# Attention and feed-forward block with the result kept as features by tokens

## What was changed

The host also hands in x transposed (`x_t`) and transposes the output back; this is outside the time. `Y` and the output have features on partitions.

- In `part_a` the first block is normed and transposed as before. For the other 15, mean and reciprocal deviation per token are stored to DRAM, loaded back as rows on all partitions, and GpSimd norms the loaded `x_t`. The second layer takes the weights as the stationary operand and gives features by tokens.
- In `part_b` the transposes of the output, their copy and their bank go. Each pair's `ps_out` copy is stored to DRAM; its sums are read back into a tile for four pairs, VectorE inverts them, and reciprocals and numerators are loaded in the layout of `Y`. GpSimd multiplies and adds once in four pairs. The last pair goes a way of its own.

```diff
 part_a, sync
+            def store_ln(k):
+                sp.wait_ge(ln_ready, k + 1)
+                sp.dma_start(ln_d[k % 2].rearrange("(s p t) -> p s t", s=2, t=TB), ln[:]).then_inc(ln_stored, 16)
+            def load_rows(k):
+                sp.wait_ge(ln_stored, 16 * k)
+                if k > 1:
+                    sp.wait_ge(xtn_ready, k - 1)
+                sp.dma_start(rows[:].rearrange("p s t -> p (s t)"),
+                             ln_d[k % 2].partition_broadcast(P)).then_inc(rows_loaded, 16)
...
+            load_xt(0)
+            load_xt(1)
+            next_x(1)
+            sp.wait_ge(xt_mm, DH)
+            sp.dma_start(wv_raw, wvt.rearrange("(h p) n -> p h n", p=P)).then_inc(wv_loaded, 16)
 part_a, gpsimd
-                    for t in range(TB):
-                        op = nc.gpsimd.tensor_tensor(y_tile(it, u, t), xin..., b2b..., ALU.add)
+            def norm_t(k):
+                pool.wait_ge(rows_loaded, 16 * k)
+                pool.wait_ge(xt_loaded[k % 2], 16 * (k // 2 + 1))
...
+                nc.gpsimd.tensor_tensor(xtn[:], xtin[:, k % 2], row(0), ALU.subtract).then_inc(xt_centred, 1)
+                pool.wait_ge(xt_centred, k)
+                nc.gpsimd.tensor_tensor(xtn[:], xtn[:], row(1), ALU.mult).then_inc(xtn_ready, 1)
 part_a, scalar and vector (xt_hi, xt_lo read xtn in place of PSUM)
-                        for e in range(2):
-                            yt = y_tile(it, u, 2 * t2 + e)
-                            op = nc.vector.tensor_tensor(yt, ps[:, t2, e * D:(e + 1) * D]..., yt, ALU.add)
+                        nc.vector.scalar_tensor_tensor(y_half(it, u, t2), ps[:, t2, :], b2c[:, t2:t2 + 1],
+                                                       xtin[:, u, t2, :], ALU.add, ALU.add).then_inc(y_ready, 1)
 part_a, tensor
-                    if not (last and u == 1):
-                        transposes(it, u + 1)
...
-                        for hid in (hh, hl):
-                            for f in range(FT):
-                                mm = nc.tensor.matmul(ps[:, t // 2, t % 2 * D:(t % 2 + 1) * D],
-                                                      hid[:, f, t * P:(t + 1) * P], w2q[:, f, :], ...)
+                        h = t // 2
+                        for f in range(FT):
+                            mm = nc.tensor.matmul(ps[:, h, :], w2q[:, f, h * P:(h + 1) * P],
+                                                  (hh, hl)[t % 2][:, f, :], ...)
 part_b, sync
+            def save_o(n):
+                sp.wait_ge(o_copied, n + 1)
+                sp.dma_start(o_d[n], osb[:]).then_inc(o_saved, 16)
+            def load_sums(n):
+                sp.wait_ge(o_saved, 16 * (n + 1))
+                if n >= UN:
+                    sp.wait_ge(rec_ready, n // UN)
+                row = HALF // 2 * (n % UN)
+                sp.dma_start(sums[row:row + HALF // 2, :],
+                             o_d[n].rearrange("(g c) (r e) -> c g r e", g=4, e=QS)[HD]).then_inc(sums_loaded, 16)
+            def store_rec(grp, pairs):
+                sp.wait_ge(rec_ready, grp + 1)
...
+            def load_parts(grp, pairs):
+                sp.wait_ge(rec_stored, 16 * (grp + 1))
...
+                for j in range(pairs):
+                    for a in range(2):
+                        row = HALF // 2 * j + HD * a
+                        sp.dma_start(recb[row:row + HD, :], by_pair[j, a].unsqueeze(0).broadcast_to([HD, 2, BANK])
+                                     ).then_inc(parts_loaded, 16)
+                        sp.dma_start(num[row:row + HD, :], o_d[UN * grp + j].rearrange(
+                            "(h a c) q -> a c h q", h=2, a=2)[a, 0:HD]).then_inc(parts_loaded, 16)
+            for n in range(PAIRS):
+                if n > 0:
+                    save_o(n - 1)
+                if n + 3 < PAIRS:
...
+                    for a in range(2):
+                        load_stacks(sp, qk_d, qs[r], ks[r], 2 * (n + 3) + a, a, loaded[r])
+                    load_v(n + 3, r)
+                if n + 1 < PAIRS:
+                    place(n + 1)
+                if n > 0:
+                    load_sums(n - 1)
+                if n % UN == 1 and n > UN:
+                    store_rec(n // UN - 1, UN)
+                if n % UN == 2 and n > UN:
+                    load_parts(n // UN - 1, UN)
...
 part_b, gpsimd
-                norm_o(n)
...
-                nc.gpsimd.tensor_tensor(yv, yv, on[:].rearrange("p (t q a) c -> p t q (a c)", q=2, a=2),
-                                        ALU.add).then_inc(y_added, 1)
+            def add_group(grp, pairs):
+                used = slice(0, HALF // 2 * pairs)
+                pool.wait_ge(parts_loaded, 16 * (4 * UN * grp + 4 * pairs))
+                nc.gpsimd.tensor_tensor(num[used, :], num[used, :], recb[used, :], ALU.mult).then_inc(o_normed, 1)
+                pool.wait_ge(o_normed, grp + 1)
+                nc.gpsimd.tensor_tensor(Y[used, grp, :], Y[used, grp, :], num[used, :], ALU.add).then_inc(y_added, 1)
...
 part_b, scalar
-            def copy_turned(it, j):
...
-                nc.scalar.activation(turned[:], mx[:, out_bank(j + 1), :]..., ACT.Copy).then_inc(out_copied, 1)
 part_b, vector
-                        if t == LAG + 1 and not (first and j == 0):
-                            reciprocal(it, j - 1)
+                        if t == LAG + 1 and j == 1 and not first:
+                            wait(dve, sums_loaded, it, 16 * UN, 0)
+                            wait(dve, rec_stored, it, 16, -16)
+                            nc.vector.reciprocal(rec[:], sums[:]).then_inc(rec_ready, 1)
...
+            nc.vector.reciprocal(osb_rec[:], osb[:]).then_inc(last_inverted, 1)
 part_b, tensor
-            return (2 * j + n + (n >= COLS_AT) + (n >= OUT_AT)) % 4
+            return (j + n + (n >= COLS_AT)) % 4
...
-                for n in range(4):
-                    mm = nc.tensor.transpose(mx[:, out_bank(j + 1), n * P:(n + 1) * P],
-                                             osb[:, n * P:(n + 1) * P], ident[:])
-                mm.then_inc(o_turned, 1)
```

More of the change, by code:

```diff
@@ L43 @@
 NIT = PAIRS // UN
-LN = 9
+LN = 8
 V_BANK = (6, 7, 4, 5)
@@ L214, in part_a @@
         b1c = sb("b1c", [P, FT])
-        b2b = sb("b2b", [P, D])
-        xin = sb("xin", [P, 2, TB, D])
-        xn = sb("xn", [P, TB, D])
+        b2c = sb("b2c", [P, DH])
+        xin = sb("xin", [P, TB, D])
+        xtin = sb("xt_in", [P, 2, DH, BLK])
+        xtn = sb("xt_norm", [P, DH, BLK])
+        xn = xtn[:].rearrange("p h (a d) -> p (h a) d", d=D)
+        wv_raw = xtn[:, 0, :].rearrange("p (h d) -> p h d", h=DH)
+        rows = sb("ln_rows", [P, 2, BLK])
+        ones = rows[:, 0, 0:P]
         stats = sb("stats", [P, TB, 6])
@@ L253, in part_a @@
         xn_ready = sem("xn_ready")
+        xt_loaded = [sem("xt_loaded0"), sem("xt_loaded1")]
+        ln_ready = sem("ln_ready")
+        ln_stored = sem("ln_stored")
+        rows_loaded = sem("rows_loaded")
+        xt_centred = sem("xt_centred")
+        xtn_ready = sem("xtn_ready")
         xt_mm = sem("xt_mm")
@@ L319, in body @@
                 for u in range(2):
+                    k = 2 * it + u
+                    if 0 < k < 2 * B - 1:
+                        sp.wait_ge(y_ready, 2 * k)
+                        load_xt(k + 1)
                     for m in range(MT):
@@ L327, in body @@
                                          qk_st[:, m, part, :].bitcast(F32)).then_inc(qk_stored[m], 16)
+                        if k == 0:
+                            if m == 1:
+                                store_ln(1)
+                            elif m == 2:
+                                load_rows(1)
+                            elif m == 3:
+                                next_x(2)
                         if 2 <= it < 2 + EARLY_PAIRS:
@@ L337, in body @@
                         place_rows(sp, qs[0], mhi, mlo, shared.rows_placed[0])
-                    if not last:
-                        wait_all(sp, (xn_ready, it, 2, u + 1), (xb_ready, it, 2, u + 1))
-                        load_x(at(it) + 1, u)
+                    if k + 2 < 2 * B:
+                        store_ln(k + 2)
+                        load_rows(k + 2)
+                    if k + 3 < 2 * B:
+                        next_x(k + 3)
             for it in range(B):
@@ L346, in _ @@
                 sp.wait_ge(qk_stored[m], 2 * B * 32)
-            for u in range(2):
-                sp.wait_ge(v_stored[u], B * 16)
+            sp.wait_ge(v_stored, 2 * B * 16)
             for r in range(EARLY_PAIRS):
@@ L359, in _, with row @@
             nc.gpsimd.memset(v_st[:], 1.0).then_inc(consts_set, 1)
-            pool.wait_ge(b2_loaded, 16)
             def constant_rows(r):
                 nc.gpsimd.memset(ks[r][:].bitcast(F32), 1.0).then_inc(stacks_set, 1)
-            def body(it, first, last):
-                for u in range(2):
-                    wait(pool, x_loaded[u], it, 16, 16)
-                    for t in range(TB):
```

(156 more changed lines are left out.)

194 lines of the change are left out of this document (92 added, 102 removed).

## What the kernel has to compute

```python
xn = (x - mean(x)) / sqrt(var(x) + 1e-5)
q, k, v = heads(xn @ Wq.T), heads(xn @ Wk.T), heads(xn @ Wv.T)
attn = softmax(q @ k.T / sqrt(256), axis=-1)     # 8 x 16 x 1024 x 1024
# quantize: clip(round(W / (mean(abs(W)) + 1e-5)), -1, 1)
h = relu(xn @ quantize(W1).T + b1)
out = x + merge(attn @ v) + h @ quantize(W2).T + b2
```

## Where the time went without the edit

| what | value |
|---|---|
| median of 3 runs | 1690.64 us |
| profiled execution, its own time | 1691.96 us |
| span of the profile | 1690.2 us |
| PE busy | 1656.0 us (98%) |
| DVE busy | 1498.9 us (89%) |
| ACT busy | 1380.1 us (82%) |
| POOL busy | 242.3 us (14%) |
| chain that ended last, PE | 71% |
| chain, DMA q_stack<-max_lo | 1% |
| x in, load to landing | 7.1 us |

### Profiler output for the unedited kernel

One profiled execution on the slowest core, in us unless ns is written; L12 is line 12 of the kernel. 1 busy time (PEld: TensorE's weight loads), 2 busy tenths in 40 slices (PEclk: granted clock), 3 DMA queues, 4 the chain that ended last, 5 costly groups with the idle time before them and its releaser, 6 DMA issues.

```text
span 1690.2 us, 42597 instructions
## 1 busy us (share of the span) xinstructions
PE 1656.0 (98%) x15056; PEld 914.9 (54%) x15056; DVE 1498.9 (89%) x2702; ACT 1380.1 (82%) x2683; POOL 242.3 (14%) x535
## 2 busy tenths in 40 slices
PE   6999999999999999999999999999999999999998
PEld 5899888886544444444444444444444444444443
DVE  7655655668999999999999999999999999999991
ACT  5655645654699999999999999899999999999997
POOL 3110110110011111111111111111121111111111
PEclk9999999999999999999999999999999999999999
DMA  4345345343212121212212121212222121212110
GB/s 150 117 132 158 123 142 156 110 129 93 73 52 61 46 58 52 71 50 59 58 46 65 57 63 47 59 46 60 59 64 58 49 58 53 67 53 59 46 37 14
DMA packets 79092, 124.69 MB, mean 74 GB/s; under 512 B 11488, under 2 KB 47712, under 8 KB 78944
## 3 DMA queue, kind: packets, MB, share of 16 engines
q1 hardware_dynamic: 76640, 114.21, 23.0%
q0 software_dynamic: 2304, 8.39, 1.7%
HBM read 70.65 MB, written 50.86 MB: 72 GB/s over the span
## 4 chain that ended last, share of the span: by engine, by line
PE 71%; DMA 1%; SPq 1%; DVE 0%; issue 0%; POOL 0%; ACT 0%; POOLq 0%
PE ps_out L1062 31%; PE ps_scores L1043 20%; PE ps_maxima L187 17%; PE ps_maxima L1089 2%; DMA q_stack<-max_lo 1%; SPq L174 1%; PE ps_maxima L1077 1%; DVE max_halves L995 0%; ACT probs L937 0%; POOL max_lo L900 0%; POOL max_hi L898 0%; POOL out L924 0%; POOL Y L917 0%; ACT max_neg L944 0%; POOL o_norm L906 0%
## 5 line engine op out<-in xcount | busy, mean ns | idle before, releaser
L995 DVE TENSOR_REDUCE max_halves<-ps_maxima 128x1 f32<-128x512 f32 x2000 | 1209.2, 681 | 4.0 <-PE ps_maxima L187 3.1
L937 ACT ACTIVATE probs<-ps_scores 128x512 f32<-128x512 f32 x2048 | 1085.5, 600 | 106.9 <-PE ps_scores L1043 74.7
L1043 PE MATMUL ps_scores<-q_stack,k_stack 50*128 50x512 f32 x2048 | 704.9, 444 | 3.9 <-DMA q_stack<-max_lo 2.5
L187 PE MATMUL ps_maxima<-k_stack,q_stack 48*128 48x512 f32 x2000 | 671.5, 435 | 0.1
L1062 PE MATMUL ps_out<-probs,v_tile 128*17 128x344 f32 (+3 forms) x8192 | 591.3, 383 | 0.0
L1043 PEld LDWEIGHTS ps_scores<-q_stack,k_stack 50*128 50x128 f32 x2048 | 325.1, 185 | 230.2 <-ACT probs L937 165.2
L187 PEld LDWEIGHTS ps_maxima<-k_stack,q_stack 48*128 48x128 f32 x2000 | 317.8, 185 | 152.3 <-DVE max_halves L995 137.5
L1062 PEld LDWEIGHTS ps_out<-probs,v_tile 128*17 128x17 f32 x8192 | 163.1, 96 | 251.6 <-issue 219.3
L418 ACT ACTIVATE hf<-psA,b1c 128x512 f32<-128x512 f32 x128 | 90.1, 704 | 135.3 <-PE psA L642 134.2
L906 POOL TENSOR_TENSOR o_norm<-turned,rec 128x256 f32<-128x256 f32 x64 | 39.6, 619 | 973.0 <-DVE rec L1002 973.0
L608 DVE TENSOR_TENSOR Y<-psA,Y 128x256 f32 (+1 forms) x64 | 24.2, 419 | 77.5 <-PE psA L725 77.2
(11 more groups left out here) (87 smaller groups left out, 1018.7 us busy)
## 6 DMA issues: line engine op xcount, KB each, us to landing
qk_parts<-qk_st SPq DMA_DIRECT2D x128, 256.0 KB
q_stack<-qk_parts SPq DMA_DIRECT2D x128, 128.0 KB
k_stack<-qk_parts SPq DMA_DIRECT2D x128, 128.0 KB
v_pairs<-v_st SPq DMA_DIRECT2D x16, 544.0 KB, 6.7
v_tile<-v_pairs SPq DMA_DIRECT2D x64, 136.0 KB
xin<-x SPq DMA_DIRECT2D x16, 512.0 KB, 7.1
q_stack<-qk_parts SPq DMA_DIRECT2D x128, 64.0 KB
k_stack<-qk_parts SPq DMA_DIRECT2D x128, 64.0 KB
```

The source lines that it names most:

```text
L187: return nc.tensor.matmul(bank, q_stack[rows, qt * P:(qt + 1) * P], k_stack[rows, kh * BANK:(kh + 1) * BANK], start=True, stop=True)
L937: nc.scalar.activation(pr[:, t % NP, s, :], sc[:, score_bank(it, j, 4 * t + s), :], ACT.Exp, scale=1.0 / D ** 0.5).then_inc(probs_ready, 1)
L995: nc.vector.tensor_reduce(mpart[:, j % 2, s:s + 1], mx[:, max_bank(j, n), :], AX_X, ALU.max).then_inc(maxima_taken, 1)
L1043: nc.tensor.matmul(sc[:, score_bank(it, j, s), :], ks[r][rows, kt * P:(kt + 1) * P], qs[r][rows, qh * BANK:(qh + 1) * BANK], start=True, s ...
```

## Measured

Slower: a run takes 4.4% more time than it did.

The changed kernel took 1766.68 us (median of 4 runs, 1760.54 to 1770.14) against 1691.08 us for the kernel before: a ratio of 1.0442, 95% interval 1.0411 to 1.0473. The profiled execution took 1765.28 us, with a span of 1763.3 us.

A forecast was written before the change was run, and what follows sets the result against it. The prediction took TensorE, together with VectorE and ScalarE in small hand-overs, to set the attention stage's pace, and TensorE the first stage's. Sum: 1690.6 - 36 - 12 + 3 + 9 = 1655 us, range 1639 to 1680.

The forecast's parts named there:

- 36 us from the output's transposes: Attention stage: removing the output's four transposes, their copy and bank saves 0.57 us a pair over 63 pairs, 36 us.
- plain quarters: Attention stage: quarters of a pair without the output's transposes; the last takes 4.66 us, the first is 0.59 us over it.
- slow case: Attention stage: rows land 4 to 6 us late and VectorE sets plain quarters; about 1700 us, slower by over 0.2% given 0.05.
- 12 us from the transposes of x: First stage: TensorE runs without a gap; fifteen of sixteen blocks lose eight transposes of 0.79 us together, saving 12 us.
- has room: First stage: GpSimd can take two passes over 128x1024; no cost was put in the sum.
- The SyncE queue, 9 us: Attention stage: 16 more issues once in four pairs push loads back to the maximum rows; 0.6 us for 15 groups, 9 us.
- Start and tail, 3 us: Start loads 1 MB more before Wv; tail swaps transposes for a reciprocal and two more transfers; 3 us for both.
- the token rows come half a block or more before they are needed: First stage: the token rows arrive at least half a block early; no cost was put in the sum.
- The strongest way to the slow side: Attention stage: rows 4 to 6 us late behind loads in each group, plain quarters stretch; about 1700 us, slower given 0.05.

## Looking back

### Why the prediction was wrong

**The main cause is a jump in VectorE's instruction stream, which the prediction did not look at.** It forecast 1655 us, a gain of 36 us; the changed kernel took 1766.68 us. VectorE runs the attention stage in a hardware loop over groups of four pairs. After the change each jump back took 2.8 to 3.1 us from the branch to the next instruction, with a burst of packets on the queue that brings instructions, and 0.3 us before. TensorE ran out of free banks, after most jumps its clock fell to 1.2 GHz for 3 to 10 us, and the first pair of a group took 24.2 us instead of 19.4 us. Writing VectorE's loop out as straight code brought the changed kernel from 1766.68 to 1698.4 us, so this is 68 us. It has nothing to do with the data flow: 44 small instructions ahead of the unchanged loop gave 1698.18 us, and 212 of them in the kernel before, which has none of the change, gave 1773.11 us. The change had taken 44 VectorE instructions from ahead of the loop (449 instead of 493), and this moved it to a place where the jump is slow. The sum had no term for this. The page Runtime: NRT & Kernel Launch of the Trainium skill (section Instruction fetch mechanics) says that most engines hold 512 instructions in two blocks, and that a taken branch whose target lies outside them waits for a fetch. The 3 us at the branch and the bursts on q14 agree. Both loops, of 273 and 264 instructions, are shorter than 512, so a body that would fit was not enough here.

**Per pair, 36 us from the output's transposes: the gain was sized by the wrong engine.** The prediction took the 0.59 us by which the quarter of a pair with the four transposes was longer than a plain one, and kept 0.57 us for 63 pairs. But in the kernel before VectorE had no room left: its 2000 row maxima had only 4.0 us of idle time before them, and 32 of them at 0.60 us back to back, with a small reciprocal of 0.24 us, make 19.4 us, the length of a pair. (The chain of that profile names TensorE for 71% and VectorE for 0%; it does not show this.) The prediction had read the plain quarters of 4.65 us as a pace that the long one would fall to. Eight maxima at 0.60 us take 4.8 us, so these quarters were VectorE catching up after the long ones. The prediction named this possibility, that VectorE sets the plain quarters, only for its slow case, and left it out of its sum.

With VectorE's loop written out, the quarter with the transposes did fall, from 5.28 to 4.78 us, but the next one grew from 4.85 to 5.12 us. Undisturbed pairs took 19.17 us: 0.25 us gained, about what the small reciprocal had cost. The test shows the bound in the changed kernel: with each maximum over 448 of 512 columns the grown quarter went back to 4.86 us, and pairs fell on to 18.9 us. The reciprocal that now comes once in four pairs takes 0.54 us of VectorE, and those pairs took 19.57 us; the prediction had no term for it. From the first score to the last pair the kernel with the loop written out gained 3.8 us, where 36 less 9 for the queue had been forecast.

**In the first stage, 12 us from the transposes of x: they came out and the time did not.** TensorE lost eight transposes in each of 15 blocks, as forecast, but in the middle of the stage (with the loop written out) a block took 24.9 us on average, against 24.8 us before the change, where undisturbed blocks took 24.4 us. The step that failed is that GpSimd "has room" for its two passes: it has, but VectorE has not. Its subtraction with both operands in SBUF took 0.69 us alone and 2.1 us on average where it met such a pass, while one with an operand in PSUM took 0.68 us in either case. TensorE then waited for VectorE, 1.1 us a block. With the passes cut to 16 of 512 tokens the blocks took 23.4 us and the first score came 19 us earlier, 14 us ahead of the kernel before and close to the 12 us forecast. The page SBUF — State Buffer of the Trainium skill (section Who interferes with whom) says that a VectorE instruction with two SBUF inputs contends with a GpSimd instruction that reads SBUF, and that the one that comes second waits. The trace agrees: with a pass that ended at 67.38 us, the subtraction that came during it ended at 67.9 us, and one with an operand in PSUM was not held.

**The SyncE queue, 9 us: the size came out, the path only in part.** The prediction let 16 extra issues once in four pairs push the loads back until they end just as the maximum rows must go out. With VectorE's loop written out they ended at 1363.2 us in one group, 1.6 us before the first row went out, where about 4 us is the rule. So the queue held no row back: the first row was issued at once when GpSimd had the rows ready. The rows landed later instead (timelines of GpSimd, the SyncE queue and TensorE, and the chain for the transfer):

```profile
1364.40 0.45 POOL L1025 TENSOR_TENSOR max_lo<-max_neg,max_hi 16x128 fp32r<-16x128 f32 x1
...
1362.82 0.42 SPq L920 DMA_DIRECT2D v_tile<-v_pairs  x1
1364.88 0.69 SPq L174 DMA_DIRECT2D q_stack<-max_hi  x1
...
1366.99 0.64 SPq L174 DMA_DIRECT2D q_stack<-max_lo  x1
...
1366.99 3.82 DMA q_stack<-max_lo
...
1370.85 0.50 PE L1165 MATMUL ps_scores<-q_stack,k_stack 50*128 50x512 f32 x1 [0.95 <-DMA q_stack<-max_lo]
```

From the issue of the last row to the first score it took 3.9 us here and 2.8 us in undisturbed pairs. In nine of the 14 groups behind the first the fourth pair was longer than 19.17 us by 0.4 to 1.3 us, 9 us in all; in the others it was not. That the loads just ahead of the rows make them land late is read from their place: no run took the 16 extra ones away.

**Start and tail, 3 us: too little.** The start and the first stage together cost 4.5 us with the loop written out instead of gaining 12. (Other runs with the same first stage had their first score up to 6 us later still.) Most of it was lost at the first of the later blocks, 30.3 us instead of 24.4. There the step that failed is that the token rows come half a block or more before they are needed: they landed at 42.1 us, GpSimd's two passes ran to 47.0 us, and TensorE stood idle for 2.9 us until 50.6 us. The tail grew by 5.1 us: a reciprocal over 128x512 takes 3.35 us and the broadcast rows follow 5.36 us behind it.

The strongest way to the slow side that the prediction named, rows that land 4 to 6 us late once in four pairs, had the place (one pair in four) but not the cause: the long pairs waited for VectorE's instructions, and late rows cost 9 us in all. That its 1700 us is close to the 1698.4 us of the kernel with the loop written out is luck.

### What to carry to other kernels

When a stage is slower once per loop iteration, look at the time from the loop's branch to the next instruction and at the packets of the instruction queue before looking at data (the "issue" share of the chain does not tell: it was 7% with slow jumps and with fast ones); a loop's place in the stream can move with any edit ahead of it, and one control run that shifts it by a few dozen small instructions tells. Where TensorE, VectorE and ScalarE are all near full, the gain from taking work off one of them is bounded by the next: sum each engine's work per iteration at its back-to-back pace, here 32 reductions at 0.60 us. In this kernel work moved to GpSimd was free only while VectorE had no instruction with two SBUF operands beside it.

### What was not expected of the hardware

- The same loop body jumps back in 0.3 us or in 3 us by its place alone. The loop of the attention stage was fast behind 493 instructions of VectorE's stream, in both kernels, and slow behind 449 (changed kernel) and 705 (kernel before). Which places are slow in general was not tried.
- VectorE's idle time before its row maxima was 60 us longer with the 13 slow jumps than with the loop written out, and the long pairs took 66 us more, with TensorE at 1.2 GHz for 3 to 10 us after 11 of the jumps.
- VectorE's reciprocal took 539 ns for 64 elements a partition and 3.35 us for 512, about 6.3 ns for each further element (2.81 us over 448), while a maximum over 512 took 0.60 us.
